# A Mamba-2 mixer with two gate weight tiles kept per unit, a token copy on ScalarE and earlier block loads

## The diff under test

The tiles `G1` 2 and 3 become the first of a unit, right behind `G0` 2 and 3 with the same weights, and use the split weights that still lie in the two slots: no load, no split. The high part of the scaled tokens is copied by ScalarE (`high_decayed`); the product with the decay is taken on GpSimd ahead of `gate_y`, and the low part is taken behind `skip`. The block loads are issued behind the first weight tile of a step.

```diff
-    [[("G1", 0, (1,)), ("G1", 1, (1,))], [("G1", 2, (1,)), ("G1", 3, (1,))], ...
+    [[("G1", 2, (1,)), ("G1", 3, (1,))], [("G1", 0, (1,)), ("G1", 1, (1,))], ...      # both units
+KEPT = (2, 3)
     for step_e, chunk, (kind, j, batches) in work:
+        kept = kind == "G1" and j in KEPT
+        out.append((step_e, chunk, Tile(kind, j, batches, n, item, step_e, w - len(KEPT) + KEPT.index(j) if kept else w, kept)))
+        n, item, w = n + 1, item + len(batches), w + (not kept)
...
-        def tile_n(g, t):
-            return t.n if g is None else g * GRP_TILES + (PRE_TILES + t.n)
+        def weight_n(g, t):
+            return t.w if g is None else g * GRP_W + (PRE_W + t.w)
...
-            if last and (off or (t.e == 1 and t.kind != "G1")):
+            if t.kept or (last and (off or (t.e == 1 and t.kind != "G1"))):
                 return None
...
@@ sync, load_tile and body
-                load_w(g, t)
+                if not t.kept:
+                    load_w(g, t)
...
-                        for t in tiles_of(e, c, last):
+                        tiles = tiles_of(e, c, last)
+                        for i, t in enumerate(tiles):
                             off, n = divmod(t.n + 4, GRP_TILES)
                             if not (last and off):
                                 load_tile(g + off, LOOP_TILES[n], last)
-                        if c2 and not (last and o2):
+                            if i == 0 and c2 and not (last and o2):
+                                load_blocks(g + o2, e2, c2)
+                        if not tiles and c2 and not (last and o2):
                             load_blocks(g + o2, e2, c2)
@@ scalar
+            def high_decayed(g, e, c):
+                if c % CPB == CPB - 1:
+                    return
+                act.wait_ge(xd_scaled, updates(g, e, c))
+                wait(act, st_ready, updates(g, e, c) - 1)
+                nc.scalar.activation(xd_hi[:], xd[:], ACT.Copy).then_inc(xdhi_ready, 1)
...
                             if not (last and o3):
                                 gaps(g + o3, e3, c3)
+                            if not (last and off):
+                                high_decayed(g + off, ne, ncn)
                         else:
                             gaps(g, e, c + 1)
                             act.wait_ge(gap_ready, s + (2 if last and o2 else 3))
                             exps(c + 1)
+                            high_decayed(g, e, c + 1)
                             if not (last and o2):
                                 exps(c2)
@@ gpsimd
+            def decay_high(g, e, c):
+                if c % CPB == CPB - 1:
+                    return
+                pool.wait_ge(xdt_ready, step(g, e, c) + 1)
+                nc.gpsimd.tensor_tensor(xd[:], xdt[:], bcast(tok[:, e, 2, c, :], 2, HD), ALU.mult).then_inc(xd_scaled, 1)
+            def decay_low(g, e, c):
+                if c % CPB == CPB - 1:
+                    return
+                pool.wait_ge(xdhi_ready, updates(g, e, c))
+                wait(pool, st_ready, updates(g, e, c) - 1)
+                nc.gpsimd.tensor_tensor(xd_lo[:], xd[:], xd_hi[:].bitcast(F32), ALU.subtract).then_inc(xd_ready, 1)
...
                                 if c < 7:
                                     scale_tokens(g, e, c + 1)
+                                    decay_high(g, e, c + 1)
                                 gate_y(g, e, c)
                                 lagged_rms(g, e, c)
                                 if not (last and off):
+                                    if c == 7:
+                                        decay_high(g + off, ne, 0)
                                     if not (last and e == 1 and c > 0):
                                         skip(g + off, ne, ncn)
-                                    decay_hidden(g + off, ne, ncn)
+                                    decay_low(g + off, ne, ncn)
```

More of the change, by code:

```diff
@@ L52, with __init__ @@
          ("H", 1, (0, 1)), ("H", 2, (0, 1)), ("H", 3, (0, 1)), ("G0", 2, (0,)), ("G0", 3, (0,))]
+KEPT = (2, 3)
 class Tile:
-    def __init__(self, kind, j, batches, n, item, e):
+    def __init__(self, kind, j, batches, n, item, e, w, kept):
         self.kind, self.j, self.batches, self.n, self.item, self.e = kind, j, batches, n, item, e
+        self.w, self.kept = w, kept
 def _tiles(work, e):
-    out, n, item = [], 0, 0
+    out, n, item, w = [], 0, 0, 0
     for step_e, chunk, (kind, j, batches) in work:
[L65 to L70, removed]
+        kept = kind == "G1" and j in KEPT
+        out.append((step_e, chunk, Tile(kind, j, batches, n, item, step_e, w - len(KEPT) + KEPT.index(j) if kept else w, kept)))
+        n, item, w = n + 1, item + len(batches), w + (not kept)
+    return out, n, item, w
+_pro, PRE_TILES, PRE_ITEMS, PRE_W = _tiles([(1, 7, w) for w in FIRST], 1)
 PROLOGUE = [t for _, _, t in _pro]
-_all, GRP_TILES, GRP_ITEMS = _tiles([(e, c, w) for e in range(2) for c in range(8) for w in WORK[e][c]], 0)
+_all, GRP_TILES, GRP_ITEMS, GRP_W = _tiles([(e, c, w) for e in range(2) for c in range(8) for w in WORK[e][c]], 0)
 STEP_TILES = [[[t for te, tc, t in _all if (te, tc) == (e, c)] for c in range(8)] for e in range(2)]
@@ L75 @@
 BANKS = 3
-assert PRE_ITEMS % BANKS == 0 and GRP_ITEMS % BANKS == 0 and GRP_TILES % 2 == 0
+assert PRE_ITEMS % BANKS == 0 and GRP_ITEMS % BANKS == 0 and GRP_W % 2 == 0
 WO_LOADS = {STEP_TILES[0][4][0].n: (0, 1, (0, 1, 2, 3)), STEP_TILES[1][4][0].n: (1, 0, (0, 1)), 2: (0, 0, (2, 3))}
@@ L301, in wslot @@
         def wslot(g, t):
-            return (t.n if g is None else PRE_TILES + t.n) % 2
+            return (t.w if g is None else PRE_W + t.w) % 2
         def tiles_of(e, c, last):
@@ L324, in raw_round @@
         def raw_round(g, t):
-            return t.n // 2 + 1 if g is None else g * (GRP_TILES // 2) + ((PRE_TILES + t.n) // 2 + 1)
+            return t.w // 2 + 1 if g is None else g * (GRP_W // 2) + ((PRE_W + t.w) // 2 + 1)
         def wo_src(j):
@@ L409, in load_w @@
             def load_w(g, t):
-                n = tile_n(g, t) - 1
+                n = weight_n(g, t) - 1
                 if g is None and t.n < 2:
@@ L463, in _ @@
                 load_elast(sp, slot, slot)
-            load_w(0, LOOP_TILES[0])
             sp.wait_ge(c_ready, 2)
@@ L471, in _ @@
                          tok_all.rearrange("p u q c h -> p (u q c h)")).then_inc(toks_stored, 16)
-            load_w(0, LOOP_TILES[1])
             load_decay(sp, 0, 0, 2)
@@ L536, in project @@
             def project(g, t):
-                n = tile_n(g, t)
+                n = weight_n(g, t)
                 ws = wslot(g, t)
@@ L970, in _ @@
             exps(1)
-            act.wait_ge(w_lo_ready, PRE_TILES + 1)
-            split_hi(0, LOOP_TILES[1])
             drain_proj(None, PROLOGUE[10])
@@ L1067, in split_lo @@
                 s = wslot(g, t)
-                pool.wait_ge(w_hi_ready, tile_n(g, t) + 1)
+                pool.wait_ge(w_hi_ready, weight_n(g, t) + 1)
                 nc.gpsimd.tensor_tensor(w_lo[:, s].rearrange("p a b -> p (a b)"), raw[:, s, :],
@@ L1128, in _ @@
                 split_both(None, t)
-            split_both(0, LOOP_TILES[0])
             skip(0, 0, 0)
@@ L1133, in _ @@
             decay_hidden(0, 0, 0)
-            split_lo(0, LOOP_TILES[1])
             pool.wait_ge(unit_loaded[0], 32)
```

## The computation

```python
proj = einsum('bsd,ed->bse', x, in_proj_w)        # gate 8192, hidden 8192, B and C 1024 each, dt 128
hs, B, C = split(silu(causal_conv4(hBC) + conv_b))  # 128 heads of 64, 8 groups
dt = clip(softplus(dt + dt_bias), 0, 100); A_cum = cumsum(dt * A)   # in chunks of 128 tokens
Y_diag = C B^T * exp(segsum) @ (hs * dt)          # within a chunk
states = einsum(B, exp(A_cum[-1] - A_cum), hs * dt)   # carried from chunk to chunk
Y = Y_diag + C @ carried_state * exp(A_cum) + hs * D
g = Y * silu(gate);  g = g * rsqrt(mean(g * g, per group) + eps) * norm_w
x = layernorm(x + g @ out_proj_w.T);  x = layernorm(x + ffn(x))
```

## Where the time went without the edit

| | before |
|---|---|
| time, median of 3 runs | 1674.83 us |
| profiled execution: time / its span | 1673.55 / 1671.7 us |
| TensorE busy | 1567.9 us, 94% |
| GpSimd busy | 1376.6 us, 82% |
| VectorE busy | 1380.4 us, 83% |
| ScalarE busy | 1230.5 us, 74% |
| mean granted TensorE clock | 0.986 of full |
| weight tile loads (256 KB) | 209 |

### Its profile

The page is one execution under the profiler, slowest core; times in us unless marked ns, Lnnn a source line. Parts: engine busy times, 40 slices in busy tenths (PEclk is TensorE's granted clock), DMA queues, the critical chain, the costliest instruction groups (busy, mean ns, idle before and its releaser), DMA issues.

```text
span 1671.7 us, 27534 instructions
## 1 busy us (share of the span) xinstructions
PE 1567.9 (94%) x8664; PEld 1268.2 (76%) x8664; DVE 1380.4 (83%) x1878; ACT 1230.5 (74%) x2391; POOL 1376.6 (82%) x1157
## 2 busy tenths in 40 slices
PE   8999998999999899999999989999998999999988
PEld 6778777877787777777777777777777777777765
DVE  6686898978978799787979879887898878978787
ACT  5798677886767776786767867877777876768764
POOL 4588788887888878898779988888798897888874
PEclk9999999999999999999999999999999999999999
DMA  3664444544454443544445443453544445354531
GB/s 111 210 197 150 149 130 150 159 127 145 124 157 144 145 131 126 168 133 147 128 123 178 133 146 116 138 177 117 157 126 154 153 127 154 109 168 140 164 113 57
DMA packets 168800, 237.45 MB, mean 142 GB/s; under 512 B 25552, under 2 KB 86992, under 8 KB 168400
## 3 DMA queue, kind: packets, MB, share of 16 engines
q1 hardware_dynamic: 167648, 235.53, 45.5%
q10 hardware_dynamic: 1008, 0.17, 0.1%
HBM read 201.53 MB, written 34.08 MB: 141 GB/s over the span
## 4 chain that ended last, share of the span: by engine, by line
POOL 31%; PE 21%; issue 19%; DVE 16%; ACT 8%; DMA 2%; SPq 2%; ACTq 0%; DVEq 0%; POOLq 0%
POOL y L1205 7%; DVE hs L1259 5%; PE proj L549 5%; PE proj L550 5%; PE proj L551 5%; POOL w_lo L1069 4%; POOL xd L1105 4%; POOL dh L1116 3%; POOL xd_lo L1109 3%; POOL xdt L1095 3%; POOL dh L1146 2%; DVE g_lo L1321 2%; ACT decay L877 2%; POOL xd_hi L1107 2%; DMA x_tok_sb<-turned_d 2%
## 5 line engine op out<-in xcount | busy, mean ns | idle before, releaser
L549 PE MATMUL proj<-x_hi,w_hi 128*128 128x512 f32 x1160 | 467.1, 403 | 22.1 <-issue 15.2
L550 PE MATMUL proj<-x_lo,w_hi 128*128 128x512 f32 x1160 | 457.1, 394 | 0.0
L551 PE MATMUL proj<-x_hi,w_lo 128*128 128x512 f32 x1160 | 456.5, 394 | 0.0
L1069 POOL TENSOR_TENSOR w_lo<-raw,w_hi 128x512 fp32r<-128x512 f32 x209 | 293.1, 1404 | 36.2 <-ACT w_hi L789 31.4
L877 ACT ACTIVATE decay<-decay,tok 128x128 f32<-128x128 f32 x1024 | 312.6, 392 | 0.0
L1259 DVE SCALAR_TENSOR_TENSOR hs<-proj,uch,hs 128x511 f32<-128x511 f32 (+2 forms) x384 | 283.6, 739 | 33.6 <-ACT hs L816 27.9
L549 PEld LDWEIGHTS proj<-x_hi,w_hi 128*128 128x128 f32 x1160 | 221.4, 191 | 73.7 <-issue 30.7
L551 PEld LDWEIGHTS proj<-x_hi,w_lo 128*128 128x128 f32 x1160 | 220.8, 190 | 47.1
L550 PEld LDWEIGHTS proj<-x_lo,w_hi 128*128 128x128 f32 x1160 | 221.4, 191 | 42.2
L1015 ACT ACTIVATE ysq<-y 128x512 f32<-128x512 f32 x128 | 80.6, 630 | 221.0 <-POOL y L1205 220.9
L1297 DVE TENSOR_TENSOR decay<-decay,cb 128x1024 f32<-128x1024 f32 x128 | 199.6, 1559 | 49.7 <-ACT decay L895 49.6
(11 more groups left out here) (142 smaller groups left out, 3051.8 us busy)
## 6 DMA issues: line engine op xcount, KB each, us to landing
decay<-acum_d SPq DMA_DIRECT2D x128, 512.0 KB, 4.6
raw<-w_t SPq DMA_DIRECT2D x209, 256.0 KB, 2.9
turned_d<-x_blk SPq DMA_DIRECT2D x112, 256.0 KB, 2.5
x_tok_sb<-turned_d SPq DMA_DIRECT2D x448, 64.0 KB, 2.1
eac<-eacum_d SPq DMA_DIRECT2D x192, 128.0 KB, 3.1
wo_raw<-wo_t SPq DMA_DIRECT2D x32, 256.0 KB, 4.3
c_new<-wo_t SPq DMA_DIRECT2D x32, 256.0 KB, 4.2
hs<-x_t SPq DMA_DIRECT2D x8, 256.0 KB, 5.8
```

What stands on the lines that cost most here:

```text
L549: nc.tensor.matmul(dst[:], w_hi[:, ws, k, :], x_hi[:, k, cols], start=(k == 0), stop=False)
L550: nc.tensor.matmul(dst[:], w_hi[:, ws, k, :], x_lo[:, k, cols], start=False, stop=False)
L551: mm = nc.tensor.matmul(dst[:], w_lo[:, ws, k, :], x_hi[:, k, cols], start=False, stop=(k == KC - 1))
L1069: nc.gpsimd.tensor_tensor(w_lo[:, s].rearrange("p a b -> p (a b)"), raw[:, s, :], w_hi[:, s].rearrange("p a b -> p (a b)").bitcast(F32), A ...
```

## Measured

The kernel now needs 3.0% less time.

The kernel takes 1625.67 us (median of 4 runs, 1623.80 to 1625.89) against 1674.76 us before in the same series: a ratio of 0.9702, with a 95% interval of 0.9685 to 0.9719. The profiled execution took 1625.62 us, with a span of 1623.8 us.

The account below looks back on a forecast made before the run. TensorE was taken to bound the steady part. From 1674.8 us, 20 for the low part's wait and 5 for unsplit weight tiles were subtracted, 5 for later gating added: 1655 us, range 1636 to 1682.

Parts of the forecast that it names:

- That TensorE bounds the steady part, and that only its idle time can be won: Steady part of a group: TensorE busy 187.56 of 200 us, idle 12.4; other engines' gains count only where they end that idle time.
- the bound of 100 us: Over eight groups, TensorE's idle time of about 12 us each can return at most about 100 us.
- The wait for the blocks: GpSimd's 61.8 us wait for turned blocks, ahead of scaling and gating, should shrink too; no size was given.
- Kept tiles counted as 5 us: At the turn of a unit, weight tiles that need no split gain 5 us.
- Low part 0.8 us earlier, 20 us won, 5 us lost through the later gating: Each step: low part net 0.8 us earlier, closing 20 of the state product's 31.7 us wait; gating 1.4 us later costs 5.
- The strongest way to a slower kernel: Later gating delays squares, sum and GpSimd's addition; exposed in a third of 96 steps costs 45 us: 1700 us; slower: 0.22.
- That ScalarE can take the copies at no charge: ScalarE loses 20 us of weight copies, gains 60 us of token copies; having 52 us idle in 200, nothing is charged.

## Review

### Why the prediction was wrong

The main cause of the gain is that the loads of the turned token blocks no longer stand behind a weight load that waits for GpSimd's split. With only the block loads moved ahead of the second weight load, the kernel took 1620.85 us against 1672.44 us, ratio 0.9703 (0.9678 to 0.9728): as much as the whole change. The prediction had the direction and the bound on the gain right, and missed its size by more than half.

- **That TensorE bounds the steady part, and that only its idle time can be won: right in the main.** Idle time fell from 103.8 to 67.7 us, which is 36 of the 48 us of span. The other 12 us came from its busy time, which the bound of 100 us had taken as fixed. 6.8 us of them stand beside clock that was withheld before and not after; what the rest is was not found.
- **The wait for the blocks was taken as a small bonus and had no term in the sum. This is the step that failed.** The text said that the 61.8 us of GpSimd's waiting "should shrink too", and then counted only the low part, the splits and the gating. It was the largest term: with only the block loads moved ahead, this wait fell from 61.8 to 7.7 us and the kernel gained 51.6 us. 43.6 of the 61.8 us lie in just two of sixteen steps, step 0 of each unit, where GpSimd has almost nothing between its split and the scaling. There the wait held up the scaling and the gating, and all engines behind them. After the whole change it is 0.8 us in all.
- **Kept tiles counted as 5 us: wrong by a factor of ten.** With the two tiles kept alone the kernel took 1620.94 us against 1672.44 us. The row that was read gave the price of the splits' work. But with 30 stand-in operations of the same shapes put back on GpSimd and ScalarE it still took 1625.27 us against 1673.54 us, so that work is worth 3 to 4 us, which the spread of the runs does not tell from nothing. What counted was the weight load of step 7, which had to wait for a split and with it all that was queued behind.
- **Low part 0.8 us earlier, 20 us won, 5 us lost through the later gating: wrong in sign.** With only that part of the change (product ahead of the gating, high part on ScalarE) the kernel took 1677.11 us against 1672.44 us, and with only the order changed and no work moved 1686.92 us, 14.5 us slower. With only the order changed, the state product waited 20.6 us less for the low part, and 31.7 us more for VectorE to read its accumulator, which in the order of the queues comes behind the gating. So about as much of that wait closed as was forecast, and another wait that grew by more had no term of its own. The gating itself started 0.38 us later on average over the 128 steps, where 1.4 us were counted. The strongest way to a slower kernel, as the prediction named it, is real, at a net cost of 14.5 us, where it had 25 (45 lost less 20 won). The whole change without this part took 1603.64 us, ratio 0.9586 (0.9571 to 0.9601), against 0.9702 with it: the part took 75 us of casts off GpSimd and made the kernel some 21 us slower.
- **That ScalarE can take the copies at no charge: not tested by itself, and doubtful.** The copies took 627 ns each, near the 622 ns taken for them, and moving the casts with the order as given gained 9.8 us (1686.92 to 1677.11). But in both kernels with the copy on ScalarE, TensorE waited 13.6 us for VectorE's `half`, in seven gaps of 1.95 us, and 1.9 us in all the others, the one with only the order changed among them. What the copy would gain with the product left behind the gating was not tried.

Why kept tiles and moved loads overlap by some 33 us of 51, and not wholly: the large wait, that of step 0 of a unit, is ended by either edit. Of the wait for the blocks, keeping the tiles leaves 1.4 us in step 0 and 4.8, 2.1 and 5.7 us in three later steps (2, 11 and 14 of a group), and moving the loads leaves 4.3 us in step 0 and 3.4 us in two later ones; together they leave 2.1 us. The kept tiles also shorten step 1 of the second unit (18.3 to 16.3 us), which the moved loads do not (18.2 us). How the rest of each part's own 18 us divides was not isolated.

### What to carry to other kernels

Read the queue that issues transfers as an engine that works in order: a load that has to wait for a slot delays every load behind it, also one whose data and buffer are long ready, and an engine can end up waiting for a transfer that its own late work held back. When an edit takes work away, ask what that work's completion released. A wait is to be placed by the step in which it falls before it is priced: 62 us spread over 128 steps is little, and 44 of them in two steps of sixteen is a stage's limit.

### What the runs showed of the hardware

TensorE's clock was halved for a few microseconds at a time, often behind a short gap in its work. Two stretches of the kernel before, by stretches of 5 us (each engine's busy time, then the clock, DMA share and GB/s):

```profile
655.00:660.00 5.00, 3.13 (x30) 2.59 (x29) 4.12 (x7) 5.00 (x13) 2.41 (x3) 1.00 0.46 157
660.00:665.00 5.00, 5.00 (x16) 3.98 (x15) 4.97 (x9) 2.00 (x5) 5.00 (x5) 0.66 0.22 67
```

TensorE had been idle for 1.87 us before 659.15 us. From 660.6 us on, its matmuls of 512 columns started 0.43 us apart, for about 3 us, and then 0.23 us again; these are the two levels, 1.2 and 2.4 GHz:

```profile
661.01 0.63 PE L599 MATMUL p_out<-wo_hi,g_lo 128*128 128x512 f32 x1
661.44 0.63 PE L597 MATMUL p_out<-wo_hi,g_hi 128*128 128x512 f32 x1
...
664.12 0.39 PE L550 MATMUL proj<-x_lo,w_hi 128*128 128x512 f32 x1
664.35 0.40 PE L551 MATMUL proj<-x_hi,w_lo 128*128 128x512 f32 x1
```

The Trainium skill, page "TensorE: Matmul & The Clock Gate", section "Part 1: The HAM clock gate", gives start-to-start times of 426.7 ns and 215.7 ns for 512 columns at the two levels, and this trace agrees with the first (0.43 us) and is somewhat above the second (0.23 us). Up to the last whole 5 us (5 us times the share of the clock not granted, summed), the clock withheld 22.1 us in the kernel before, 15.3 us after the change, 10.2 us with either the kept tiles or the moved loads alone, and 5.3 us with both. So a wait that is taken from TensorE may give back more than its own length: 16.8 of the 69.9 us of the best kernel stand beside clock that was no longer withheld.

A gap by itself does not decide it. In the kernel before, TensorE had 27 gaps of over 1.5 us, and its clock fell 12 times before its last matmul; after the change 10 gaps and 9 falls; with the loads moved alone 10 and 5; with both parts and without the tokens' part 2 and 2. Of the seven gaps of 1.95 us that TensorE spends waiting for VectorE's `half` in the whole change, five had a fall within 1.6 us behind them. No run changed a gap and nothing else, so that the gaps are the cause is not shown.
